# Corner sums of a deformable convolution: both additions on VectorE, five plain transposes per tile on TensorE

**Profile.** The page is one execution under the profiler, slowest core; times in us unless marked ns, Lnnn a source line. Parts: engine busy times, 40 slices in busy tenths (PEclk is TensorE's granted clock), DMA queues, the critical chain, the costliest instruction groups (busy, mean ns, idle before and its releaser), DMA issues.

```text
span 6905.6 us, 66772 instructions
## 1 busy us (share of the span) xinstructions
PE 3977.4 (58%) x26416; PEld 3534.3 (51%) x26416; DVE 3305.2 (48%) x4109; ACT 1739.8 (25%) x3402; POOL 2859.0 (41%) x2617
## 2 busy tenths in 40 slices
PE   5853375678544575668645386569644385453333
PEld 4851265577433565568623385468632284442222
DVE  4348523544487433445477434354478443432332
ACT  2124234211233133321133124221223124210000
POOL 0000002534465343434455543443455443466676
PEclk9955555577555555569555555558655555555555
DMA  2920543468332753459322754339523554433332
GB/s 50 175 39 18 80 114 95 103 150 161 79 83 75 152 142 93 99 117 193 90 73 77 143 136 106 102 90 201 104 74 86 119 131 121 110 92 100 97 95 84
DMA packets 841172, 733.40 MB, mean 106 GB/s; under 512 B 644164, under 2 KB 721380, under 8 KB 837764
## 3 DMA queue, kind: packets, MB, share of 16 engines
q1 hardware_dynamic: 716444, 389.23, 28.3%
q0 software_dynamic: 124416, 339.90, 17.4%
HBM read 612.97 MB, written 117.51 MB: 106 GB/s over the span
## 4 chain that ended last, share of the span: by engine, by line
PE 34%; DVE 26%; issue 10%; another core or an unknown queue 9%; ACT 8%; POOL 5%; SPq 4%; DMA 4%; DVEq 0%; POOLq 0%; ACTq 0%; PEldq 0%
PE b_p L483 7%; POOL e_gb L2001 5%; DVE e_vw L2064 4%; PE d_p L1420 4%; ACT f_xall L1821 3%; SPq L1356 2%; PE e_pw L2015 2%; PE d_p L1439 2%; PE e_pv L2030 2%; PE f_p L1727 2%; DVE e_vw L2068 2%; PE c_p L905 2%; PE a_p L616 1%; DVE gn_red L434 1%
## 5 line engine op out<-in xcount | busy, mean ns | idle before, releaser
L2001 POOL DMA_INDIRECT e_gb<-corner_table,e_idx x2592 | 2843.9, 1097 | 4025.6 <-DVE e_vw L2064 1981.2
L2015 PE MATMUL e_pw<-wk,e_vt 128*128 128x64 f32 x2304 | 504.8, 393 | 953.4 <-ACT e_vt L2041 848.9
L2064 DVE TENSOR_TENSOR e_vw<-e_gb,e_pc 128x1024 f32<-128x1024 f32 x576 | 757.0, 1349 | 619.1 <-DMA e_gb<-corner_table,e_idx 309.7
L2015 PEld LDWEIGHTS e_pw<-wk,e_vt 128*128 128x128 f32 x2304 | 468.9, 300 | 1018.5 <-ACT e_vt L2041 898.5
L2030 PE MATMUL e_pv<-shifts,e_vw 128*128 128x128 f32 x2304 | 508.5, 395 | 142.1 <-DVE e_vw L2068 75.3
L2030 PEld LDWEIGHTS e_pv<-shifts,e_vw 128*128 128x128 f32 x2304 | 449.7, 224 | 148.2 <-DVE e_vw L2068 78.0
L483 PE MATMUL b_p<-b_x,b_tt 100*100 100x96 f32 x4096 | 407.7, 258 | 33.7 <-issue 33.0
L483 PEld LDWEIGHTS b_p<-b_x,b_tt 100*100 100x100 f32 x4096 | 393.0, 175 | 44.8 <-issue 43.9
L1420 PE MATMUL d_p<-d_wd,d_px 120*96 120x48 f32 x2048 | 343.5, 357 | 101.6 <-DMA d_px<-x_halo 61.9
L2040 ACT ACTIVATE e_vt<-e_pv 128x512 f32<-128x512 f32 x288 | 170.2, 591 | 901.2 <-remote 406.7
L1420 PEld LDWEIGHTS d_p<-d_wd,d_px 120*96 120x96 f32 x2048 | 342.2, 258 | 106.6 <-DMA d_px<-x_halo 63.2
(11 more groups left out here) (304 smaller groups left out, 7349.1 us busy)
## 6 DMA issues: line engine op xcount, KB each, us to landing
b_tt<-zl SPq DMA_DIRECT2D x256, 234.0 KB
b_tt<-zl SPq DMA_DIRECT2D x128, 390.0 KB
e_gb<-corner_table,e_idx POOLq DMA_INDIRECT x2592
d_px<-x_halo SPq DMA_DIRECT2D x32, 1152.0 KB
corner_table<-f_xn SPq DMA_DIRECT2D x128, 288.0 KB
f_xall<-xpad SPq DMA_DIRECT2D x8, 2400.0 KB
x_halo<-d_xo SPq DMA_DIRECT2D x128, 144.0 KB
d_wd<-zl SPq DMA_DIRECT2D x8, 1890.0 KB, 19.8
```

The costliest lines, as they stand in the source:

```text
L2001: nc.gpsimd.indirect_dma_start(self.gb[k][:, 4 * q:4 * q + 4, :].rearrange("p a c -> p (a c)"), None, T.table[m], off)\
L2015: nc.tensor.matmul(o, self.vt[:, q, :], T.wk[:, q, :], start=(q == 0), stop=False)
L2064: v.tensor_tensor(dst, self.gb[k][:, 4 * k0:4 * k1, :].rearrange("p (k a) c -> p k a c", a=4), bc(w, [128, k1 - k0, 4, C], 3), ALU.mult).t ...
```

**Starting point.**

- median of three runs: 6910.6 us
- profiled execution, its own time: 6907.34 us
- its span: 6905.6 us
- granted TensorE clock, mean: 0.6
- PE busy: 3977.4 us (58%), 26416 instructions
- PEld busy: 3534.3 us (51%), 26416 instructions
- DVE busy: 3305.2 us (48%), 4109 instructions
- ACT busy: 1739.8 us (25%)
- POOL busy: 2859.0 us (41%)

**Computes.**

```python
# at each pixel and each of the 9 taps: a position py, px shifted by a learned offset
val = gather(y0, x0)         * ((1 - wy) * (1 - wx)) \
    + gather(y0, x0 + 1)     * ((1 - wy) * wx) \
    + gather(y0 + 1, x0)     * (wy * (1 - wx)) \
    + gather(y0 + 1, x0 + 1) * (wy * wx)           # (b, h, w, 9, 64)
out = einsum('bhwkc,kcf->bhwf', val, kernel) + bias # 9*64 products per output
x = x + out
```

**Patch.** VectorE makes a second addition per tile, of the 576 elements per partition of half 1 to half 0, behind the first. TensorE then transposes only the sum: five transposes per tile in place of ten, with no accumulation. The semaphore `e_add` counts two per tile.

```diff
@@ turns (TensorE)
-        pe.wait_ge(S.e_add, t + 1)
+        pe.wait_ge(S.e_add, 2 * t + 2)
         for q in range(5):
             nq = min(2, KK - 2 * q)
             if q == 4 and t % 6 == 0:
                 pe.wait_ge(S.e_res, t // 6 + 1)
             dst = self.psv[:, q, :] if q < 4 else self.psw
-            for a in range(2):
-                last = nc.tensor.matmul(dst, vw[:, a, 2 * q:2 * q + nq, :].rearrange("p k c -> p (k c)"), T.ident[:, :],
-                                        start=(a == 0), stop=(a == 1), is_transpose=True)
+            last = nc.tensor.transpose(dst, vw[:, 0, 2 * q:2 * q + nq, :].rearrange("p k c -> p (k c)"), T.ident[:, :])
         last.then_inc(S.e_v_full, 1)
@@ weigh (VectorE)
         v.tensor_tensor(vw[:, 0:2, :, :], vw[:, 0:2, :, :], vw[:, 2:4, :, :], ALU.add).then_inc(S.e_add, 1)
+        dve.wait_ge(S.e_add, 2 * t + 1)
+        v.tensor_tensor(vw[:, 0, :, :], vw[:, 0, :, :], vw[:, 1, :, :], ALU.add).then_inc(S.e_add, 1)
```

**Effect.** New time over old: 1.0042, so close to no change.

| | |
|---|---|
| changed kernel, median of 16 runs | 6944.56 us (6916.83 to 6957.33) |
| kernel before, 16 runs beside it | 6912.22 us (6875.74 to 6928.73) |
| ratio | 1.0042, 95% interval 1.0029 to 1.0055 |
| forecast | 6,882 us, range 6,825 to 6,945 |

The change makes the kernel slower by 0.42%, some 29 us by the ratio (the medians lie 32 us apart), where about 30 us faster was forecast. The measured time is just inside the upper end of the range that was given, but on the other side of the kernel before. In a later comparison, beside a kernel before of 6960.90 us, the ratio was 1.0009 (0.9996 to 1.0021); so the loss is small there and may be nothing, but a gain is seen in neither.

What follows compares the result with a forecast made beforehand. Neither TensorE nor VectorE was taken to bound the kernel for long; only work on the path counts. 92 us off and 70 us on, about 20 us less, with perhaps another 10 us, gave 6,882 us, range 6,825 to 6,945.

Steps and rivals of the forecast that it cites:

- a guess on unexplained waits: Perhaps another 10 us less if some unexplained waits follow the number of TensorE instructions, which falls by 5,760 of 52,832.
- VectorE's term: One more add per tile, 0.7 us, about 200 us in all; on the path in about 35%: 70 us added.
- TensorE's term: Half the transposes leave TensorE; of about 184 us they hold on the chain, half, 92 us, is gained.
- The closing stretch: In the closing stretch gathers lead, both engines wait some 20 us at a time; neither add nor transposes bound it.
- The stated way to the other side: TensorE's savings swallowed, 50 us less; adds count in full through VectorE-led stages, half the tiles, 100 us more: 6,960 us.

**Why the forecast was wrong.**

The forecast set a saving on TensorE against a cost on VectorE and took the saving to be the larger: 92 us off, 70 us on. The main cause of the measured loss is that it is the other way round. The second addition alone made the kernel 81 us slower (ratio 1.0117, 1.0090 to 1.0143), and five transposes in place of ten, alone, made it only 65 us faster (0.9906, 0.9885 to 0.9926). The two add up to +16 us; both together measured +29 us, within what the intervals of the parts leave open. Of the 61 us between the sum of the forecast's terms and the measurement, 27 are the saving on TensorE (92 forecast, 65 measured), 11 the cost on VectorE (70 and 81), 10 a guess on unexplained waits, and 13 the part by which both halves together cost more than one by one.

**VectorE's term was near.** It was 0.7 us per tile, on the path in about 35% of the tiles, a share read from how much of the first addition lies on the chain of waits. Measured: 0.758 us (218 us in all), and 81 of the 218 us in the time, 37%; the forecast's 70 us lie within the interval of the measured cost (62 to 99 us). The Trainium skill ("VectorE: DVE Perf Modes", "The TRN2 errata") gives (N + 151) / 0.96 ns for a float32 `tensor_tensor` add of N elements; an estimate by it for 576 elements is 757 ns, and the trace has 758 ns. The fixed part, which the forecast put at 0.1 us without a row for it, is 0.158 us by the two additions of the trace (twice 0.758 less 1.358 us). The add is paid nearly in full where VectorE leads: in the first part of stage l of the last group 13 adds are busy 9.85 us, the chain holds 9.1 us of them, and that part is 9.1 us longer (286.5 us against 277.4 us). In all, stage l lost 37 us in the changed kernel. But the cost is not confined to it: with the second addition alone stage l lost 40 us, and stages f, b and a 36, 21 and 15 us.

**TensorE's term is the step that failed.** The forecast halved the time that the transposes held on the chain (184 us by its reading), took the other 92 us for a gain, and left the price of every other matmul and the rest of the chain as they were. The chain itself came out as it had it: the kept traces, read by line in full, give the transposes 184 us of the chain before and 94 us in the changed kernel, and the new add 68 us. But all the rest of the chain grew by 66 us, 34 of them in TensorE's other pieces (how the growth splits between the engines is not steady from one execution to the next). So the time that leaves the chain at one place is not a gain by itself. And the transposes also kept TensorE's clock up. Without half of them the mean granted clock fell from 0.600 to 0.573, and the matmuls that the change does not touch were busy 129.9 us longer, against 273.4 us taken from the transposes (338 us by the forecast). What five transposes alone do save is found in stages d (32 us of the 53 us between the profiled executions) and a (19 us), which had little full clock to lose: together 86 of 1,312 us. In stages b and c, where the convolutions fill TensorE, which ran 570 us at the full clock before and to which the forecast pointed for its saving, 54 tiles brought nothing (+2 and +5 us). At the 0.85 us per tile of d and a they would have brought some 46 us (an estimate from these lengths).

That the clock is the reason is shown for stage c. There the changed kernel got none of the full clock; with each transpose of the stage issued twice, 120 more in all, the clock rose from 0.50 to between 0.57 and 0.60, TensorE was busy 334 us in place of 368 us, the stage fell from 523 to 506 us and the whole kernel from 6965.5 to 6950.4 us on the same chip. With the second addition left out, the same doubling brought the clock back too, but left the stage as long as it was (524 us against 526 us): ten transposes cost no more than five there. So what the five transposes fewer should have saved in that stage, 25 us by an estimate from 1.06 us a tile, the lower clock took back. For stage b this is not shown: doubling the transposes in stages b and c raised its time at the full clock from 430 to 491 us, but left its length at 671 us against 665, and that stage took 655 and 681 us in two kernels that do nearly the same in it.

**The closing stretch was read rightly**: neither part moved the last f stage, which begins at 5,724 us before, by more than 10 us of its 1,182.

**The guess that unexplained waits follow the number of TensorE's instructions, worth 10 us, found no support.** With five transposes alone the two kinds of them hold 10% and 9% of the chain, against 9% and 10% before. The number was also wrong: 2,880 instructions go, not 5,760.

**The stated way to the other side** (the saving swallowed by the next wait, 50 us, against an add counted in full in half of the tiles, 100 us, 6,960 us in all) had the direction right, and its sizes are near the 65 and 81 us measured. Its mechanism is only in part what happened: in stage c it was the clock that took the saving, and the add counts for 37%, spread over most stages. That the 6,944.6 us measured lie close to it is in part luck.

What stays open: why the changed kernel is 0.42% slower in one comparison and 0.09% (-0.04 to 0.21) in another; why the added VectorE work, with ten transposes kept, made stage c shorter by 28 us; and why the higher clock shortens stage c only where the second addition is made.

**What to carry to other kernels.**

Before taking work off TensorE, look at the granted clock of the stretches where it runs: where a stretch lives on short phases at the full clock, as stage c does here (72 of 521 us), taking out cheap, dense matmuls can make those that stay dearer, and the busy time removed is not the time gained. When work moves between two engines, price each side from its own stages, since the side that leads in one stage pays in full there, while the other's saving vanishes. Making one half of the change at a time (81 us and 65 us here) told more than the sum of both, which nearly cancelled.

**Unexpected behaviour of the hardware.**

More work made a stage faster: 120 float32 transposes of 128 columns were added to stage c of the changed kernel, and TensorE's busy time in the stage fell from 368.5 to 334.4 us, with the granted clock up from 0.50 to between 0.57 and 0.60 and the stage 17.7 us shorter. And in 671 us of the closing stretch, where the kernel before reached the full clock eight times, for 3 to 10 us each (mean 0.54), half the transposes per tile gave 0.50 without a break. Little hung on it there: the last f stage took 1,182 us before and 1,186 us in the changed kernel.
